# A graph kernel in two passes over the adjacency: first-pass sums built transposed on column halves, the small block of the second pass moved to its start, the closing norms shared out anew

## The chip, the cores and the metric

The kernel runs on one core of one Trainium2 chip. The metric is the device time of one execution in microseconds; lower is better. A stretch of the trace is given in microseconds from the start of the span, which runs from the first to the last instruction.

## The reference

Two graph layers, each followed by a residual and a layer norm. `adj` is a 4096 x 4096 matrix of zeros and ones (1 with probability 1/2048), `x` is 4096 x 64, all float32.

```python
# layer 0 (A = adj, r = relationship_features)
msgs_nbr   = A.T @ (x @ W_nobj + b_nobj)
aggregated = (x @ W_obj + b_obj) + msgs_nbr + (r @ W_rel + b_rel)
scores     = (x @ Wa_w[:d] + (r @ Wa_w[d:]).T + Wa_b) * A
attention  = softmax(scores, axis=1)
attn_agg   = einsum('ij,ik->ik', attention, aggregated)
x = layernorm(x + x @ W_skip + b_skip + attn_agg)
# layer 1
support = x @ weight
mask = adj != 0;  rank = cumsum(mask, axis=1);  deg = rank[:, -1:]
k = minimum(deg, 100);  pos = rank - (deg - k)
w = mask * where(pos > 0, 0.5 ** (k - pos), 0)
x = layernorm(x + w @ support + bias)
```

So the first layer needs every element of `adj` once for the scores and once for `A.T @ y`, and the second layer needs, per row, the ones counted from the right end, with weights that halve from one to the next.

## The kernel before

**First pass (layer 0).** `adj` is read once, as 32 units of 512 rows by 1024 columns (2 MB each): 8 groups of rows `g`, and in each the 4 column ranges `q` = 3, 2, 1, 0. A unit has 4 tiles of 128 rows. For each tile TensorE writes the sums of the two score terms into a PSUM buffer (`zb`, two buffers of 1024 columns, L807), VectorE multiplies by the tile of `adj` and takes the row maximum (L601), GpSimd negates the maximum (L362), and ScalarE takes exp with the row sum (L461). TensorE also accumulates `A.T @ y`: `y` is split into three bf16 parts (`parts`, 3 x 64 columns), and the upper halves of the fp32 words of `adj` are its bf16 values. In the kernel before, a 128 x 128 block of `adj` is the stationary operand and 64 columns of `parts` the moving one (L817), 24 matmuls for each of 8 blocks `b`; the result lies in `acc[q]` with nodes on partitions. When the last group has passed, `combine` (L648) adds `acc[q]` to the kept rows on VectorE, and GpSimd and VectorE make the first layer norm in 8 batches; `shift` (L867) and `save_parts` (L671) put the normed rows into `parts` for the second pass.

**The loads.** SyncE issues them in order. The first 6 units find free room; each later one waits until the unit 4 before it has been read by TensorE (`unit_read`) and by VectorE (`scored`), L271 and L272. Then come the 132 panels of `adj_t` (the transpose): 33 blocks of up to 127 rows times 4 pairs of column groups, panel `j` being 128 rows by 1024 columns (512 KB), with 31 slots. Block 0 had only 32 rows (128 KB).

**Second pass (layer 1).** The blocks `k` are worked from the last to the first, since the ranks count from the right; `PAIR_ORDER` lists (block, pair). For a panel `j`: `count` (L835) multiplies a triangular matrix with the panel and gives, in three PSUM buffers, a number whose ReLU (L499, ScalarE, 2 tiles a panel) is, read as bits, the bf16 weight; `products` (L851) multiplies `parts[k]` with the weights, 6 matmuls on column halves of the array, into `acc`. The running count is carried to the next block of the same pair by a copy of one row (L725, VectorE), which writes into the panel `after` once that panel has landed. `lag(j)` says how many panels `products` runs behind `count` in TensorE's program.

**The end.** For each pair `m` of column groups: ScalarE copies the sums out of PSUM (`save_sums`, L480), TensorE multiplies them by the weight matrix (`multiply_sums`, L875), VectorE adds the kept rows (`last_a`, L681), GpSimd or ScalarE squares (L422, L514), VectorE sums (`last_b`, L634 and L635), ScalarE takes the root (L484), VectorE inverts and polishes it (`last_c`, L694 and L640 to L642), GpSimd or VectorE multiplies (L427, L699), and SyncE stores (L288). The table that ScalarE needs for roots is loaded at L507.

## Time and profile before

| | |
|---|---|
| median of 3 runs | 375.09 us (374.84 to 375.47) |
| the profiled execution | 375.58 us, its span 373.8 us |
| mean granted TensorE clock | 0.984 |
| TensorE, ScalarE, VectorE, GpSimd busy | 89%, 87%, 78%, 38% of the span |
| read from HBM | 137.17 MB |

The time of the profiled execution is 1.8 us longer than its span. An engine's busy share is a mean over stages: first pass about 24 to 192 us, second pass about 192 to 360 us, then the closing norms. Of the transfers, the profile gives the rate in each fortieth of the span.

### The profile page before, as it was taken

How to read it: one execution, taken by the hardware profiler on the slowest of the kernel's cores; microseconds unless marked ns; L12 is line 12 of the kernel's file. 1: busy time of each engine (PE TensorE's matmuls, PEld its weight loads, DVE VectorE, ACT ScalarE, POOL GpSimd, SP SyncE). 2: the span in 40 equal slices, each digit the busy share in tenths (PEclk: the TensorE clock that was granted, in tenths of full speed). 3: DMA queues.
4: the chain of work that ended last, by engine and by line, in shares of the span. 5: the costliest groups of instructions: out<-in, count | busy, mean ns of one | idle time of the engine just before them, and what ended most of it. 6: DMA issues, size and time to landing. Idle time of an engine off the chain costs nothing.

```text
span 373.8 us, 12457 instructions
## 1 busy us (share of the span) xinstructions
PE 334.4 (89%) x4936; PEld 218.4 (58%) x4936; DVE 292.0 (78%) x544; ACT 324.2 (87%) x554; POOL 140.4 (38%) x295
## 2 busy tenths in 40 slices
PE   3998989999989899998859999999999999999970
PEld 3976767677767676766634544444445555555440
DVE  3777989899989899998975788777767676665475
ACT  1668888999898989897897999999999999999861
POOL 5715558511111111111780474647372907000042
PEclk9999999999999999999998999999999999999995
DMA  7999899999999999999999999999999999999213
GB/s 272 416 408 407 302 364 369 412 408 408 406 409 405 408 405 408 408 407 409 407 406 409 409 407 408 409 406 408 408 409 408 405 410 407 407 408 323 78 30 84
DMA packets 40745, 139.02 MB, mean 372 GB/s; under 512 B 6896, under 2 KB 7280, under 8 KB 40688
## 3 DMA queue, kind: packets, MB, share of 16 engines
q1 hardware_dynamic: 40400, 138.00, 94.1%
q8 instruction: 40, 0.66, 0.7%
q10 hardware_dynamic: 288, 0.23, 0.2%
q14 instruction: 17, 0.14, 0.1%
HBM read 137.17 MB, written 1.05 MB: 370 GB/s over the span
## 4 chain that ended last, share of the span: by engine, by line
PE 68%; DMA 15%; DVE 7%; issue 6%; ACT 4%; SPq 0%; DVEq 0%; ACTq 0%
PE acc L817 22%; PE acc L851 15%; PE zb L807 14%; PE zb L835 12%; DMA ahead<-in_adj_t 9%; DMA area_a<-in_adj_t 4%; PE zb L777 4%; DVE scores L601 2%; ACT scores L461 2%; ACT area_z L499 1%; DMA ahead<-in_xr_t 1%; PE zb L867 1%; PE acc L764 1%; DVE ahead L725 1%; DVE ln L634 1%
## 5 line engine op out<-in xcount | busy, mean ns | idle before, releaser
L499 ACT ACTIVATE area_z<-zb,floor 128x512 uint16<-128x512 f32 x264 | 158.2, 715 | 6.4 <-PE zb L835 5.8
L461 ACT ACTIVATE scores<-scores,negmax 128x1024 f32<-128x1024 f32 x128 | 146.4, 1145 | 17.6 <-POOL negmax L362 13.7
L601 DVE CUSTOM_DVE_ANT_0 scores<-area_a,zb 128x1024 f32<-128x1024 f32 x120 | 140.0, 1217 | 11.8 <-PE zb L807 9.0
L817 PEld LDWEIGHTS acc<-parts,area_a 128*128 128x128 bf16 x2880 | 101.4, 98 | 41.0 <-issue 13.0
L817 PE MATMUL acc<-parts,area_a 128*128 128x64 bf16 x2880 | 107.1, 193 | 10.9 <-issue 10.6
L851 PE MATMUL acc<-area_z,parts 128*64 128x512 bf16 x792 | 109.4, 380 | 0.2 <-ACT area_z L499 0.2
L807 PE MATMUL zb<-area_z 128*128 128x512 bf16 x256 | 76.5, 380 | 2.4 <-DVE top L601 1.7
L725 DVE COPY ahead<-area_z 1x1024 uint16<-1x1024 uint16 x64 | 48.9, 769 | 28.1 <-ACT area_z L499 16.3
L725 DVE COPY area_a<-area_z 1x1024 uint16<-1x1024 uint16 x64 | 50.3, 787 | 22.3 <-DMA area_a<-in_adj_t 13.5
L851 PEld LDWEIGHTS acc<-area_z,parts 128*64 128x64 bf16 x792 | 48.7, 109 | 30.3 <-ACT area_z L499 2.4
L362 POOL TENSOR_SCALAR negmax<-top 128x1 f32<-128x1 f32 x116 | 24.2, 209 | 109.1 <-DVE top L601 109.1
L835 PE MATMUL zb<-ahead,rank 128*64 128x512 bf16 (+1 forms) x272 | 45.0, 402 | 5.0 <-DVE ahead L725 2.0
L835 PE MATMUL zb<-area_a,rank 128*64 128x512 bf16 x256 | 41.5, 395 | 0.9 <-DVE area_a L725 0.9
L382 POOL TENSOR_TENSOR ln<-ln,power 128x4 f32<-128x4 f32 x8 | 13.7, 1714 | 55.5 <-DVE ln L635 55.5
L835 PEld LDWEIGHTS zb<-ahead,rank 128*64 128x64 bf16 (+1 forms) x272 | 15.8, 109 | 28.4 <-ACT area_z L499 21.8
L835 PEld LDWEIGHTS zb<-area_a,rank 128*64 128x64 bf16 x256 | 15.4, 107 | 23.4 <-ACT area_z L499 18.1
L461 ACT ACTIVATION_READ_ACCUMULATOR scores<-scores,negmax 128x1 f32 x128 | 23.8, 186 | 0.0
L422 POOL TENSOR_TENSOR scores<-scores 128x512 f32<-128x512 f32 x3 | 3.1, 1039 | 43.1 <-DVE scores L681 43.1
L807 PEld LDWEIGHTS zb<-area_z 128*128 128x128 bf16 x256 | 16.2, 98 | 4.3 <-issue 2.7
L777 PE MATMUL zb<-w_all,ahead 128*128 128x194 f32 x64 | 13.6, 376 | 5.8 <-DMA ahead<-in_xr_t 5.8
L777 PEld LDWEIGHTS zb<-w_all,ahead 128*128 128x128 f32 x64 | 12.7, 223 | 6.0 <-issue 5.8
L601 DVE DVE_READ_ACCUMULATOR2_ANT top<- 128x1 f32 x128 | 10.6, 83 | 0.0
(96 smaller groups left out, 226.2 us busy)
## 6 DMA issues: line engine op xcount, KB each, us to landing
area_a<-in_adj SPq DMA_DIRECT2D x30, 2048.0 KB, 12.6
ahead<-in_adj_t SPq DMA_DIRECT2D x64, 512.0 KB, 15.7
area_a<-in_adj_t SPq DMA_DIRECT2D x64, 512.0 KB, 15.6
ahead<-in_adj SPq DMA_DIRECT2D x2, 2048.0 KB, 15.6
ahead<-in_xr_t SPq DMA_DIRECT2D x4, 512.0 KB, 7.5
out<-rows_kept SPq DMA_DIRECT2D x4, 256.0 KB, 2.6
ahead<-in_adj_t SPq DMA_DIRECT2D x4, 128.0 KB, 15.6
vecs<-in_vecs ACTq DMA_DIRECT2D x1, 161.0 KB, 2.7
```

Of the source, the lines that this page charges most:

```text
L362: nc.gpsimd.tensor_scalar(negmax[:, g * GT + t, q:q + 1], top[:, n % SC:n % SC + 1], -1.0, None, ALU.mult).then_inc(max_ready, 1)
L382: link(nc.gpsimd.tensor_tensor(inv, var, power[:, at], ALU.pow))
L461: nc.scalar.activation(scores[:, n % SC, :], scores[:, n % SC, :], ACT.Exp, bias=negmax[:, g * GT + t, q:q + 1], accum_out=sums[:, g * GT ...
L499: nc.scalar.activation(weights[:, n % RING, :], vb[n % 3], ACT.Relu, bias=floor[:, first:first + 1]).then_inc(w_made, 1)
L601: nc.vector.tensor_tensor_reduce(out=scores[:, n % SC, :], in0=unit_area(g, q)[:, t, :], in1=zb[n % 2][:, :], scale=1.0, scalar=-3.0e38, o ...
L634: yield nc.vector.tensor_reduce(total, square, AX, ALU.add)
L725: nc.vector.tensor_copy(upper_bits(panel(after)[0:1, :]), weights[0:1, 2 * j % RING:2 * j % RING + 2, :].rearrange("p a i -> p (a i)")).th ...
L777: last = mm(proj_bank(p)[:, t % 2, :], xr_t[:, t * P:(t + 1) * P], w_all[:, :], start=n % 2 == 0, stop=True, skip_group_check=True)
L807: last = mm(zb[n % 2][:, h * ZC:(h + 1) * ZC], z_rows[:, row * P:(row + 1) * P], z_cols[:, unit_cols(q, h * ZC, ZC)], start=True, stop=True)
L817: last = mm(acc[q][:, b * D:(b + 1) * D], upper(unit_area(g, q)[:, t, b * P:(b + 1) * P]), parts[:, row + 1, k * D:(k + 1) * D], start=g = ...
L835: last = mm(vb[n % 3][half, :], rank[0:at + rows, int(first), half], upper(panel(j)[0:at + rows, n % 2 * ZC:(n % 2 + 1) * ZC]), start=True ...
L851: last = mm(sums_of(m)[h * D:(h + 1) * D, :], parts[:, k, i * D:(i + 1) * D], weights_bf[:, (2 * j + h) % RING, :], start=k == NB - 1 and ...
```

## The change

First pass: `parts` becomes the stationary operand (64 columns) and 512 columns of `adj` the moving one, the two 512-column halves of a unit on the two column halves of the array, 6 matmuls a tile; the matmuls of L807 are also put on column halves, 4 a tile. The sums then lie transposed in `acc[q]`, and are turned around once at the end: a copy to `turned` (ScalarE for q = 3 and 2, VectorE for 1 and 0), 4 transposes by TensorE (`turn`), then `combine`. Second pass: the small block is now block 32, the first one worked, `adj_t` has a row of zeros ahead, and pairs 0 and 1 run one block ahead of pairs 2 and 3. `lag` is 3, and 1 for the last 10 panels (before: 2 from panel 119). The end: `save_sums` of pairs 0 and 1 go to VectorE, the root becomes one function that gives the inverse root, its table is loaded 40 tiles before the end, squares are shared anew, and the sums are added in place.

```diff
-STEPS = NB + PAIRS - 1
-PAIR_ORDER = [(NB - 1 - (s - m), m) for s in range(STEPS) for m in reversed(range(PAIRS)) if 0 <= s - m < NB]
+PAIR_ORDER = [(NB - 1 - s + m // 2, m) for s in range(NB + 1) for m in range(PAIRS) if 0 <= s - m // 2 < NB]
...
-    return 3 if j < 119 else 2
+    return 3 if j < len(PAIR_ORDER) - 10 else 1
...
-    return (0, 1, FIRST_BLK) if k == 0 else (FIRST_BLK + BLK * (k - 1) - 1, 0, P)
+    return (BLK * k, 0, P) if k < NB - 1 else (BLK * k + 1, 1, N - BLK * k)
...
+            def save_acc(q):
+                act.wait_ge(unit_read, GROUPS * UNITS - q)
+                nc.scalar.activation(acc_copy(q), acc[q][:, :], ACT.Copy).then_inc(acc_saved, 1)
...
+                        if (g, t) == (GROUPS - 1, 1) and q in (1, 2):
+                            save_acc(q + 1)
...
-                if n == TOTAL - 3:
-
-                    nc.scalar.activation(ln[:, 0, 4, :], power[:, :], ACT.Sqrt, scale=-1.0)
+                if n == TOTAL - 40:
+
+                    nc.scalar.activation(ln[:, 0, 4, :], power[:, :], ACT.Abs_reciprocal_sqrt, scale=-1.0)
...
             def combine(q):
                 rows = slice(q * QB, (q + 1) * QB)
-                dve.wait_ge(unit_read, GROUPS * UNITS - q)
+                dve.wait_ge(acc_turned, UNITS - q)
...
-            unit(g + 1, 2, extra=chain([None], combines([3])))
+            unit(g + 1, 2, extra=chain([None] * 3, combines([3])))
...
-            for _ in chain(paced(share_a(1)), combines([2, 1, 0])):
+            for _ in paced(share_a(1)):
                 pass
-
-            jobs = []
+            save_acc(1)
+            save_acc(0)
+            combine(2)
+
+            jobs = [combines([1])]
...
+                if j == PAIR_AT[0, 0] + 1:
+                    save_sums(0)
+                if j == PAIR_AT[0, 1] + 1:
+                    save_sums(1)
...
-                    for t in range(GT):
-                        row = (GROUPS - 1 - g) * GT + t
-                        for k in range(3):
-                            last = mm(acc[q][:, b * D:(b + 1) * D], upper(unit_area(g, q)[:, t, b * P:(b + 1) * P]), parts[:, row + 1, k * D:(k + 1) * D],
-                                      start=g == 0 and b == 0 and t == 0 and k == 0, stop=True, skip_group_check=True)
+                    for k in range(3):
+                        for h in range(2):
+                            last = mm(acc[q][h * D:(h + 1) * D, :], parts[:, row + 1, k * D:(k + 1) * D], upper(unit_area(g, q)[:, t, h * ZC:(h + 1) * ZC]),
+                                      start=g == 0 and t == 0 and k == 0, stop=True, skip_group_check=True)
                 last.then_inc(unit_read, 1)
+
+            def turn(q):
+
+                pe.wait_ge(acc_saved, UNITS - q)
+                for i in range(0, ZC, P):
+                    last = nc.tensor.transpose(acc[q][:, i:i + P], acc_copy(q)[:, i:i + P], identf[:, :])
+                last.then_inc(acc_turned, 1)
...
-                for m in range(2):
-                    if j == TAKE_AT[m] + 1:
-                        multiply_sums(m)
+                if j == PAIR_AT[0, 0] + 3:
+                    multiply_sums(0)
+            multiply_sums(1)
```

On TensorE, where the first pass ends and the second begins, before (L807 score sums, L817 `A.T @ y`, L835 `count`, L867 `shift`, L851 `products`):

```order
L807 MATMUL zb<-area_z 128x512 x2
L817 MATMUL acc<-area_a,parts 128x64 x24
L835 MATMUL zb<-ahead,rank 64x512 x4
L867 MATMUL zb<-x_split,band 64x192 x6
L835 MATMUL zb<-ahead,rank 64x512 x12
L851 MATMUL acc<-area_z,parts 64x512 x6
```

And the same place after the change, from the turn of `acc[2]` on (L825 and L834 are the first pass, L842 is `turn`, L861 `count`, L893 `shift`, L877 `products`; three tiles that repeat the two rows of L825 and L834 are left out):

```order
L842 MATMUL acc<-identf,turned 128x128 x4
L825 MATMUL zb<-area_z 64x512 x4
L834 MATMUL acc<-area_a,parts 64x512 x6
...
L861 MATMUL zb<-ahead,rank 64x512 x4
L893 MATMUL zb<-x_split,band 64x192 x6
L861 MATMUL zb<-ahead,rank 64x512 x4
L842 MATMUL acc<-identf,turned 128x128 x4
L861 MATMUL zb<-ahead,rank 64x512 x8
L842 MATMUL acc<-identf,turned 128x128 x4
L877 MATMUL acc<-area_z,parts 64x512 x6
```

A tile has 10 matmuls where it had 26, and two of the four turns stand between the first counts of the second pass. At its end TensorE's program was, before (L875 is `multiply_sums`):

```order
L875 MATMUL acc<-w_l,scores 128x128 x4
L835 MATMUL zb<-ahead,rank 64x512 x4
L851 MATMUL acc<-area_z,parts 64x512 x6
L835 MATMUL zb<-ahead,rank 64x512 x4
L851 MATMUL acc<-area_z,parts 64x512 x6
L835 MATMUL zb<-ahead,rank 64x512 x4
L851 MATMUL acc<-area_z,parts 64x512 x6
L875 MATMUL acc<-w_l,scores 128x128 x4
L851 MATMUL acc<-area_z,parts 64x512 x12
L875 MATMUL acc<-w_l,scores 128x128 x8
```

And it is, after the change (L901 is `multiply_sums`):

```order
L901 MATMUL acc<-w_l,scores 128x128 x4
L861 MATMUL zb<-ahead,rank 64x512 x4
L877 MATMUL acc<-area_z,parts 64x512 x6
L861 MATMUL zb<-ahead,rank 64x512 x4
L877 MATMUL acc<-area_z,parts 64x512 x6
L901 MATMUL acc<-w_l,scores 128x128 x4
L877 MATMUL acc<-area_z,parts 64x512 x6
L901 MATMUL acc<-w_l,scores 128x128 x8
```

The first two multiplications by the weight matrix stand nearer to the end, and behind the last count one panel's products are left instead of two. ScalarE's program at the end was, before (L499 is a ReLU tile, L480 `save_sums`, L484 the root):

```order
L499 ACTIVATE area_z<-zb,floor 128x512 x252
L480 ACTIVATE scores<-acc 128x512
L499 ACTIVATE area_z<-zb,floor 128x512 x6
L480 ACTIVATE scores<-acc 128x512
L507 ACT_TABLE_LOAD
L507 ACTIVATE ln<-power 128x8
L499 ACTIVATE area_z<-zb,floor 128x512 x2
L480 ACTIVATE scores<-acc 128x512
```

And it is, after the change (L508 ReLU, L484 `save_sums`, L493 the root, L489 a square):

```order
L508 ACTIVATE area_z<-zb,floor 128x512 x221
L513 ACT_TABLE_LOAD
L513 ACTIVATE ln<-power 128x8
L508 ACTIVATE area_z<-zb,floor 128x512 x39
L484 ACTIVATE scores<-acc 128x512 x2
L493 ACTIVATE ln<-ln 128x8
L489 ACTIVATE scores<-rows_kept 128x512
```

Two copies and the table load no longer stand between the last 8 ReLU tiles.

## Rows read from the trace of the kernel before

**Rows 1.** The page: its head, and GB/s in 40 slices.

```profile
span 373.8 us, 12457 instructions
...
GB/s 272 416 408 407 302 364 369 412 408 408 406 409 405 408 405 408 408 407 409 407 406 409 409 407 408 409 406 408 408 409 408 405 410 407 407 408 323 78 30 84
```

**Rows 2.** Waits of VectorE in 200 to 346: us, times, longest.

```profile
DVE area_a L725 <- DMA area_a<-in_adj_t: 13.5, 27, 0.9
DVE ahead L725 <- DMA ahead<-in_adj_t: 11.1, 21, 1.0
```

**Rows 3.** Busy time by stretch; last three columns clock, DMA share, GB/s.

```profile
20.00:45.00 25.00, 21.84 (x452) 16.87 (x451) 20.74 (x43) 19.35 (x33) 9.88 (x28) 1.00 0.94 367
45.00:70.00 25.00, 23.14 (x521) 17.98 (x517) 23.05 (x41) 22.29 (x39) 18.72 (x38) 1.00 1.00 379
193.00:280.00 87.00, 85.16 (x790) 41.22 (x792) 64.01 (x99) 84.97 (x147) 45.76 (x56) 0.98 1.03 408
280.00:345.00 65.00, 63.54 (x553) 35.87 (x551) 43.02 (x64) 61.77 (x102) 17.62 (x23) 1.00 1.02 397
```

**Rows 4.** The same view, where the last loads land.

```profile
350.00:351.00 1.00, 1.00 (x12) 0.36 (x8) 0.14 (x1) 1.00 (x3) 0.00 (x0) 1.00 0.04 12
```

**Rows 5.** Timeline of TensorE, first pass: start, us, what, [idle before].

```profile
29.28 0.73 PE L817 MATMUL acc<-parts,ahead 128*128 128x64 bf16 x19 [1.05 <-issue]
...
30.28 0.86 PE L817 MATMUL acc<-parts,ahead 128*128 128x64 bf16 x24
...
31.41 0.86 PE L817 MATMUL acc<-parts,ahead 128*128 128x64 bf16 x24
...
103.99 0.22 PE L817 MATMUL acc<-parts,area_a 128*128 128x64 bf16 x2 [0.73 <-issue]
110.27 0.31 PE L817 MATMUL acc<-parts,area_a 128*128 128x64 bf16 x5 [0.55 <-issue]
```

**Rows 6.** Timeline of VectorE, tiles 1, 12 and 13 of the first pass.

```profile
24.36 1.22 DVE L601 CUSTOM_DVE_ANT_0 scores<-ahead,zb 128x1024 f32<-128x1024 f32 x1
...
39.33 1.22 DVE L601 CUSTOM_DVE_ANT_0 scores<-area_a,zb 128x1024 f32<-128x1024 f32 x1
...
40.47 1.22 DVE L601 CUSTOM_DVE_ANT_0 scores<-area_a,zb 128x1024 f32<-128x1024 f32 x1
```

**Rows 7.** Timeline of TensorE at the end of the second pass.

```profile
348.54 0.62 PE L835 MATMUL zb<-ahead,rank 128*64 128x512 bf16 x4
348.99 0.81 PE L851 MATMUL acc<-area_z,parts 128*64 128x512 bf16 x6
349.64 0.61 PE L835 MATMUL zb<-ahead,rank 128*64 128x512 bf16 x4
...
352.16 1.16 PE L875 MATMUL acc<-w_l,scores 128*128 128x128 f32 x8
...
359.41 0.84 PE L851 MATMUL acc<-area_z,parts 128*64 128x512 bf16 x6 [0.24 <-ACT area_z L499]
```

**Rows 8.** The page's costliest groups: weight loads of `products`.

```profile
L851 PEld LDWEIGHTS acc<-area_z,parts 128*64 128x64 bf16 x792 | 48.7, 109 | 30.3 <-ACT area_z L499 2.4
```

**Rows 9.** Timeline of ScalarE at the end of the second pass.

```profile
346.47 4.92 ACT L499 ACTIVATE area_z<-zb,floor 128x512 uint16<-128x512 f32 x8 [0.43 <-PE zb L835]
...
356.08 0.60 ACT L480 ACTIVATE scores<-acc 128x512 f32<-128x512 f32 x1
356.70 1.28 ACT L507 ACT_TABLE_LOAD   x1
```

**Rows 10.** Timeline of VectorE from 346 to the end.

```profile
346.69 0.74 DVE L725 COPY ahead<-area_z 1x1024 uint16<-1x1024 uint16 x1 [0.19 <-DMA ahead<-in_adj_t]
...
362.87 1.00 DVE L640 TENSOR_TENSOR ln<-ln 128x8 f32<-128x8 f32 x1
...
370.07 0.69 DVE L699 TENSOR_TENSOR rows_kept<-scores,ln 128x512 f32<-128x512 f32 x1
```

**Rows 11.** Timeline of GpSimd in the same stretch.

```profile
362.80 1.04 POOL L422 TENSOR_TENSOR scores<-scores 128x512 f32<-128x512 f32 x1 [0.90 <-DVE scores L681]
```

134 lines of the change are left out of this document (69 added, 65 removed).

## The prediction

> **What bounds the kernel now.** I read the transfer rate first. It stands at 405 to 410 GB/s in nearly all slices from the eighth to the thirty-sixth [rows 1], which is the rate it never passes for long. So the loads set the time over most of the span, and what counts is where they stand still and how much work lies behind the last of them. The fifth to seventh slices show 302, 364 and 369 GB/s. By stretch that is 367 GB/s in 20 to 45 and 379 in 45 to 70 [rows 3]; against 408 the lost time is 25 x (1 - 367/408) = 2.5 us and 25 x (1 - 379/408) = 1.8 us, together 4.3 us.
>
> Next, who waits for the loads in the second pass: from 200 to 346 VectorE's row copies wait 48 times for a panel to land, 24.6 us together [rows 2]. TensorE and ScalarE are busy 85 of 87 us from 193 to 280 while they work off what has gathered, and from 280 they follow the loads [rows 3]. A panel of 512 KB takes 0.524/408 = 1.285 us to load. TensorE needs 348.54 to 349.64 = 1.10 us a panel, of which 0.45 us is `count` and 0.65 us `products` [rows 7], and ScalarE 4.92/8 x 2 = 1.23 us [rows 9]. So at full backlog a panel is worked in some 1.23 us against 1.285.
>
> Last, the end. Transfers have stopped by about 350.3: 12 GB/s in 350 to 351 [rows 4]. The last products begin at 359.41 and take 0.65 us [rows 7], so they end at 360.1, 9.8 us behind the last landing. VectorE's last instruction ends at 370.07 + 0.69 = 370.8 [rows 10], 10.7 us on; the last store and the end take 3.0 us more, to 373.8 [rows 1].
>
> **The first pass, step by step.** Before, TensorE's tile took 30.28 to 31.41 = 1.13 us [rows 5], VectorE's 39.33 to 40.47 = 1.14 us [rows 6]. Neither alone explains the lost time: 12 tiles ran from 24.36 to 40.47, 16.1 us, where 12 x 1.14 = 13.7. What is late is TensorE's own instruction stream: gaps that wait for nothing in the profile, 1.05 us at 29.28 and again 0.73 and 0.55 at 103.99 and 110.27, 6.3 us apart [rows 5]. In 6.3 us there are some five tiles of 26 matmuls with as many weight loads, about 256 instructions; with equal times of TensorE and VectorE each gap goes through. After the change a tile has 10 matmuls, so the same count of instructions spans 12.8 tiles. The Trainium skill, "Runtime: NRT & Kernel Launch", section on instruction fetch, says that engines refill code in blocks of 256 instructions and that the cost is mostly hidden; the spacing agrees with the trace, the hiding does not (1.05 us at 29.28), and by the page's word nothing would be gained here.
>
> The price of the new tile: 4 matmuls of `count`'s form, 0.45 us, and 6 of `products`' form, 0.65 us [rows 7]; together 1.10 us, 0.03 less than before. So the pace goes to VectorE's 1.14 us. I take one gap in the first 12 tiles: the twelfth ends at 24.36 + 13.7 + 0.9 = 39.0, not 40.47 [rows 6]. It frees the seventh load, so that comes 1.5 us earlier, and 1.0 of the 2.5 us stay. Later units then take 4.6 to 4.8 us against 5.14 us for 2 MB, so I leave 0.2 of the 1.8 us. **Term 1: 3.1 us less.** Bounds: 1.0 (only the pace of single tiles) and 4.3 (all).
>
> The same rows weigh a rule that speaks against this. Six matmuls with 64-column weights pass in 0.65 us [rows 7] though one such load takes 109 ns [rows 8], so the loads are hidden. The Trainium skill, "TensorEngine Tiling (Array Packing)", section Restrictions, says that column tiling switches fast weight load off; were ten loads a tile to show in full at 109 ns [rows 8], a tile would cost 2.2 us.
>
> The added turns: four transposes of fp32 128 x 128 are nearest to one `multiply_sums`, 1.1 us [rows 7]; a copy of 128 x 512 out of PSUM 0.60 us [rows 9]. Four of each add up to 7 us on several engines; two pairs stand in the last units and two between the first counts of the second pass, together perhaps 3 us of delay there, at the least nothing. With the tiles at 1.2 us instead of (40.47 - 24.36)/12 = 1.34, the first pass as a whole ends several microseconds sooner and pays for it. And the loads run on: 31 panels are 40 us of room. I cost the turns at nothing; without that cover they cost 3 us. If the delay were over some ten microseconds, the second pass would no longer catch up with the loads by 345.
>
> **The second pass and its end.** Same panels, same matmuls, but the four panels of 128 KB (0.32 us each) now come first, where the engines have room. Before, four such panels were among the last eight: they land faster than anyone can work. The last landing moves to 350.3 - 3.1 = 347.2 = T. The last six panels are all full now, so they land 1.285 us apart, the first of them at T - 6.4, where panel 126 of before was there when its row copy began at 346.69, 3.6 us ahead of the last [rows 10]. Behind T follow the row copy 0.74 us [rows 10], `count` 0.45, two ReLUs 1.23, and products 0.65, with some 0.5 of hand-overs: T + 3.6. ScalarE no longer has two copies at 0.60 and the table load at 1.28 in this stretch [rows 9]; that load now stands 20 panels earlier and is caught up at 0.05 us or more a panel, nearly. On TensorE both `multiply_sums`, 1.1 us each [rows 7], stand between the last panels: some 0.9 us of them shows. VectorE's two copies stand between its last row copies and are covered by the 1.285 us a panel. So the last products end at T + 4.5 instead of T + 9.8. **Term 2: 5.3 us less.** Bounds: 2.5 (the two copies and the table load alone, 2.48) and 6.2 (nothing between).
>
> **The norms.** From the last products VectorE's chain was 10.7 us. Four inversions of 0.2 us fall away, the order changes. Laid out anew with 0.65 to 0.7 us for each sum, 0.8 to 1.1 for each variance, 0.6 for each polish, and the squares of pairs 2 and 3 on ScalarE, I get 9.4 us, and 10.2 with GpSimd in the way: an 8-element instruction took 1.00 us at 362.87 [rows 10] while GpSimd's product ran from 362.80 to 363.84 [rows 11], and `last_multiply` runs there still. **Term 3: 0.5 us less.** Bounds: 0.5 more and 1.5 less. The last store stays at 3.0 us.
>
> **The sum.** 375.58 - 3.1 - 5.3 - 0.5 = 366.7 us for an execution like the profiled one. That execution was 0.5 us over the median of 375.09, so I say 366.2 us.
>
> **The rivals.**
> - *The starved start stays* (chance 0.13). Another link of the first units (GpSimd's maxima, ScalarE's four score buffers) holds the seventh load where it was. For it: ScalarE needs 1.14 us a tile too. Against: its waits begin after the gaps of TensorE. Terms 2 and 3 alone give 369.3 us.
> - *The end stays long* (0.10). The second pass reaches 345 with a backlog, or the switch of the lag to 1 and the new copies hold TensorE: then only the loads' 3.1 us count, 372.0 us. For it: ScalarE's 1.23 us is near 1.285; against: the waits of [rows 2] begin far before 345.
> - *A better end* (0.09). The rate falls already in the slices 323 and 78 GB/s [rows 1]; if the drain of the last 10 us becomes even and term 3 reaches its bound, some 3.5 us more, 362.7 us.
> - *Nothing comes of it* (0.04): the turns and the later ready sums take back all that the ends give, 375 us.
> - *Slower* (0.06). The column halves do not overlap when `adj` itself streams. A tile then costs 10 x 0.22 = 2.2 us, over the loads' 1.285 us for 512 KB, and the first pass grows by 128 x 0.9 = 117 us, to about 480 us. It decides from 1.35 us a tile on, where 128 x 0.07 eats the 8.9 us. Against: `products` streams different data through both halves and takes 0.65 us for six [rows 7]; for it: no row shows stationary `parts` with words of `adj` moving.
>
> **How the numbers follow.** The forecast has 0.58; its own range, from the middle of its bounds, is 363.5 to 368.8 us. The range from 362.5 to 370.6 us takes in the starved start and most of the better end, and leaves out the long end, no effect and slower, together 0.20. A measurement of this kernel tells about 0.2% (0.8 us) from no change: faster 0.90, the same 0.04, slower 0.06.
>
> **What the changed profile should show.** GB/s near 400 in slices six and seven, and a fifth slice over 340. TensorE's gaps 14 to 15 us apart in the first pass. VectorE waiting for panels well before 250. The last landing at 347, the last products within 5 us of it, about 13 us more to the end. The prediction is wrong if tiles of the first pass cost over 1.2 us on TensorE, if VectorE hardly waits for panels late in the second pass, or if a long gap opens between the last row copy and the first closing sum.

## The result and the profile after

The changed kernel takes 371.16 us (median of 17 executions, 369.52 to 375.18), the kernel before beside it 374.84 us (17, 373.24 to 376.09). The ratio is 0.9928 (interval 0.9905 to 0.9952): 0.7% faster, where 366.2 us, 2.4% below 375.09, was forecast, and outside the range of 362.5 to 370.6 us. The sign was right, the size was not.

The profiled execution took 370.99 us, so it stands for the median. Its page, head and GB/s as in [rows 1], with TensorE's clock, the chain by engine, and what VectorE's row copies wait for:

```profile
span 369.3 us, 8393 instructions
...
PEclk9999999999999999999886999999999999999996
...
GB/s 272 411 406 410 366 395 414 407 408 410 409 410 407 407 408 408 411 408 392 281 409 409 409 409 410 408 407 409 411 408 407 408 409 408 408 408 410 131 2 114
...
PE 49%; ACT 24%; DVE 17%; issue 5%; POOL 4%; DMA 1%; SPq 0%; DVEq 0%
...
L737 DVE COPY ahead<-area_z 1x1024 uint16<-1x1024 uint16 x64 | 49.6, 776 | 22.5 <-ACT area_z L508 22.1
L737 DVE COPY area_a<-area_z 1x1024 uint16<-1x1024 uint16 x64 | 50.3, 788 | 19.1 <-ACT area_z L508 18.3
```

Slices five to seven are filled, 366, 395 and 414 GB/s where 302, 364 and 369 stood [rows 1]. But a new hole, 392 and 281, has opened in slices 19 and 20, at the end of the first pass, and the clock falls behind it. And the last two lines answer to [rows 2]: the row copies no longer wait for a transfer anywhere, only for ScalarE's ReLU. The second pass never catches up with its loads.

The stretches of [rows 3] and [rows 4] again (engines, then clock, DMA share, GB/s):

```profile
20.00:45.00 25.00, 24.26 (x224) 14.62 (x222) 23.11 (x50) 21.44 (x37) 11.29 (x32) 1.00 0.99 393
45.00:70.00 25.00, 24.78 (x218) 12.05 (x216) 24.56 (x43) 23.62 (x41) 18.15 (x38) 1.00 1.02 405
193.00:280.00 87.00, 85.60 (x774) 40.26 (x776) 65.19 (x100) 82.97 (x144) 43.81 (x54) 0.96 1.03 409
280.00:345.00 65.00, 63.85 (x598) 29.94 (x596) 45.92 (x68) 64.03 (x111) 19.37 (x25) 1.00 1.01 402
345.00:346.00 1.00, 1.00 (x12) 0.37 (x8) 0.58 (x2) 1.00 (x2) 0.00 (x0) 1.00 0.40 164
346.00:347.00 1.00, 1.00 (x10) 0.36 (x8) 0.47 (x2) 1.00 (x3) 0.00 (x0) 1.00 0.12 49
```

ScalarE is busy 64.0 of 65 us from 280 to 345 and TensorE 63.9: the engines set the pace there. The last panel has landed by about 346.5, where it was 350.3 [rows 4].

What comes between the passes, on TensorE (start, us, what, idle time before):

```profile
173.28 0.66 PE L842 MATMUL acc<-identf,turned 128*128 128x128 f32 x4 [1.63 <-ACT turned L467]
...
178.51 0.62 PE L825 MATMUL zb<-area_z 128*64 128x512 bf16 x4 [1.13 <-DVE top L606]
...
182.39 1.11 PE L842 MATMUL acc<-identf,turned 128*128 128x128 f32 x4 [2.58 <-ACT turned L467]
183.43 1.06 PE L825 MATMUL zb<-area_z 128*64 128x512 bf16 x4
184.29 1.49 PE L834 MATMUL acc<-area_a,parts 128*64 128x512 bf16 x6
...
193.17 0.64 PE L861 MATMUL zb<-ahead,rank 33*64 33x512 bf16 x2 [1.70 <-ACT area_z L508]
...
198.40 1.34 PE L877 MATMUL acc<-area_z,parts 128*64 128x512 bf16 x6
```

TensorE stands 1.63 and 2.58 us in front of the two turns of the last units, until ScalarE has copied the sums. The copy itself stands in ScalarE's program behind the second exp of the next unit (`save_acc` in the change), and that one waits for VectorE:

```profile
180.62 1.15 ACT L461 ACTIVATE scores<-scores,negmax 128x1024 f32<-128x1024 f32 x1 [0.82 <-DVE negmax L596]
...
181.76 0.57 ACT L467 ACTIVATE turned<-acc 128x512 f32<-128x512 f32 x1
```

So VectorE waits for TensorE, TensorE for ScalarE's copy, and the copy for a tile of VectorE's. Behind the second turn's wait the same four transposes take 1.11 in place of 0.66 us, and six products 1.49 in place of 0.84: that is its lower clock. VectorE, in the same places:

```profile
173.97 0.69 DVE L660 TENSOR_TENSOR rows_kept<-acc,rows_kept 128x512 f32<-128x512 f32 x1 [1.30 <-PE acc L842]
...
176.90 0.42 DVE L639 TENSOR_REDUCE ln<-tmp_b 128x4 f32<-128x256 f32 x1 [0.94 <-POOL tmp_b L377]
...
184.68 1.22 DVE L606 CUSTOM_DVE_ANT_0 scores<-area_a,zb 128x1024 f32<-128x1024 f32 x1 [2.83 <-PE zb L825]
```

With one more wait of 0.47 us these are 5.5 us of standing still on the engine that paces the first pass. What that does to the lead shows at the twelfth tile from the end, after the change and before it:

```profile
167.83 1.22 DVE L606 CUSTOM_DVE_ANT_0 scores<-area_a,zb 128x1024 f32<-128x1024 f32 x1 [0.46 <-ACT scores L461]
```

```profile
174.20 1.22 DVE L601 CUSTOM_DVE_ANT_0 scores<-area_a,zb 128x1024 f32<-128x1024 f32 x1 [1.41 <-PE zb L807]
```

The first pass is 6.4 us ahead there, and its last tile starts at 188.85 where it started at 188.76: nothing of the lead is left. The clock and the transfers through it (same columns as the stretches above):

```profile
176.00:178.00 2.00, 1.38 (x14) 0.51 (x10) 1.10 (x2) 1.24 (x2) 1.84 (x4) 1.00 1.02 229
...
182.00:184.00 2.00, 1.61 (x8) 1.03 (x10) 0.00 (x0) 1.47 (x3) 1.77 (x4) 0.60 1.02 285
184.00:186.00 2.00, 2.00 (x14) 0.82 (x12) 1.30 (x3) 0.00 (x0) 1.76 (x5) 0.55 1.00 397
...
192.00:194.00 2.00, 0.83 (x3) 0.39 (x4) 0.85 (x2) 2.00 (x5) 1.27 (x2) 0.66 1.02 408
194.00:196.00 2.00, 1.88 (x8) 0.73 (x7) 1.78 (x3) 1.48 (x4) 1.03 (x2) 0.50 1.04 412
196.00:198.00 2.00, 1.64 (x7) 0.93 (x8) 1.45 (x3) 1.72 (x4) 0.00 (x0) 0.50 1.01 404
198.00:200.00 2.00, 2.00 (x13) 0.56 (x11) 1.33 (x2) 0.30 (x1) 0.00 (x0) 0.63 1.05 418
```

A granted clock of 0.50 is the level of 1.2 GHz, 1.00 that of 2.4. From 182 to 186, 2 x 2 x (0.40 + 0.45) = 3.4 us lie at the lower level, and from 192 to 200 another 2 x 2 x (0.34 + 0.50 + 0.50 + 0.37) = 6.8 us; worked out the same way, the kernel before has 3.4 us in all. I call this sum **the low clock** of a run: 10.2 us here.

The end, TensorE then ScalarE:

```profile
340.72 2.11 PE L877 MATMUL acc<-area_z,parts 128*64 128x512 bf16 x18
...
351.27 1.16 PE L901 MATMUL acc<-w_l,scores 128*128 128x128 f32 x8
...
355.99 0.84 PE L877 MATMUL acc<-area_z,parts 128*64 128x512 bf16 x6
```

```profile
343.09 8.53 ACT L508 ACTIVATE area_z<-zb,floor 128x512 uint16<-128x512 f32 x14 [0.94 <-PE zb L861]
352.81 2.42 ACT L508 ACTIVATE area_z<-zb,floor 128x512 uint16<-128x512 f32 x4 [1.19 <-PE zb L861]
```

VectorE's last instruction:

```profile
365.31 0.69 DVE L709 TENSOR_TENSOR rows_kept<-rows_kept,ln 128x512 f32<-128x512 f32 x1
```

The last products end at 355.99 + 0.65 = 356.6, 10.1 us behind the last landing; before it was 9.8. Against [rows 7] they come 3.4 us sooner. From there to VectorE's last instruction it is 366.0 - 356.6 = 9.4 us where it was 10.7 [rows 10], and 3.3 us to the end where it was 3.0. So -3.4 - 1.3 + 0.3 = -4.4, and the spans differ by 373.8 - 369.3 = 4.5 us.

### The profile page after: what moved, and what is told of

It is laid out like the page before. It is cut to its first block, busy times and chain, and to the rows that moved or that the text cites. A ratio compares the mean times of both kernels' runs of the same rounds, so it can differ in the third digit from the quotient of the medians.

```text
span 369.3 us, 8393 instructions
## 1 busy us (share of the span) xinstructions
PE 333.9 (90%) x2904; PEld 167.2 (45%) x2904; DVE 293.2 (79%) x544; ACT 321.0 (87%) x555; POOL 139.8 (38%) x294
## 4 chain that ended last, share of the span: by engine, by line
PE 49%; ACT 24%; DVE 17%; issue 5%; POOL 4%; DMA 1%; SPq 0%; DVEq 0%
PE acc L877 23%; ACT scores L461 22%; PE zb L861 17%; DVE scores L606 12%; PE zb L796 4%; POOL rows_kept L355 3%; PE zb L893 1%; DMA ahead<-in_xr_t 1%; PE acc L842 1%; DVE top L606 1%; POOL negmax L364 1%; ACT area_z L508 1%; PE acc L783 1%; PE zb L825 1%; DVE ln L639 1%
## 5 line engine op out<-in xcount | busy, mean ns | idle before, releaser
L508 ACT ACTIVATE area_z<-zb,floor 128x512 uint16<-128x512 f32 x264 | 155.1, 734 | 6.2 <-PE zb L861 6.1
L877 PE MATMUL acc<-area_z,parts 128*64 128x512 bf16 x792 | 107.6, 380 | 0.1
L834 PE MATMUL acc<-area_a,parts 128*64 128x512 bf16 x720 | 103.1, 390 | 0.0
L825 PE MATMUL zb<-area_z 128*64 128x512 bf16 x512 | 79.1, 384 | 8.9 <-DMA area_a<-in_adj 6.2
L834 PEld LDWEIGHTS acc<-area_a,parts 128*64 128x64 bf16 x720 | 43.6, 109 | 36.0 <-issue 0.9
L877 PEld LDWEIGHTS acc<-area_z,parts 128*64 128x64 bf16 x792 | 43.8, 109 | 34.2 <-ACT area_z L508 3.0
L861 PE MATMUL zb<-ahead,rank 128*64 128x512 bf16 (+1 forms) x272 | 44.8, 402 | 3.1 <-ACT area_z L508 1.7
L825 PEld LDWEIGHTS zb<-area_z 128*64 128x64 bf16 x512 | 24.3, 108 | 48.5 <-DVE top L606 21.1
L861 PE MATMUL zb<-area_a,rank 128*64 128x512 bf16 x256 | 41.5, 395 | 1.1 <-ACT area_z L508 1.1
L384 POOL TENSOR_TENSOR ln<-ln,power 128x4 f32<-128x4 f32 x8 | 13.6, 1700 | 54.1 <-DVE ln L640 54.0
L861 PEld LDWEIGHTS zb<-ahead,rank 128*64 128x64 bf16 (+1 forms) x272 | 14.9, 109 | 26.0 <-ACT area_z L508 17.5
L861 PEld LDWEIGHTS zb<-area_a,rank 128*64 128x64 bf16 x256 | 14.0, 108 | 24.6 <-ACT area_z L508 18.6
L424 POOL TENSOR_TENSOR scores<-rows_kept 128x512 f32<-128x512 f32 x2 | 2.1, 1040 | 40.5 <-DVE rows_kept L694 40.5
L796 PEld LDWEIGHTS zb<-w_all,ahead 128*128 128x128 f32 x64 | 13.2, 231 | 6.2 <-issue 6.0
L375 POOL TENSOR_TENSOR tmp_a<-rows_kept,small 128x256 f32<-128x256 f32 x8 | 7.3, 907 | 10.2 <-DVE rows_kept L660 10.2
## 6 DMA issues: line engine op xcount, KB each, us to landing
area_a<-in_adj_t SPq DMA_DIRECT2D x64, 512.0 KB, 15.8
```

Source lines behind the costliest of these rows:

```text
L384: link(nc.gpsimd.tensor_tensor(inv, var, power[:, at], ALU.pow))
L508: nc.scalar.activation(weights[:, n % RING, :], vb[n % 3], ACT.Relu, bias=floor[:, first:first + 1]).then_inc(w_made, 1)
L796: last = mm(proj_bank(p)[:, t % 2, :], xr_t[:, t * P:(t + 1) * P], w_all[:, :], start=n % 2 == 0, stop=True, skip_group_check=True)
L825: last = mm(zb[n % 2][half:half + P // 2, h * ZC:(h + 1) * ZC], z_rows[:, row * P + half:row * P + half + P // 2], z_cols[:, unit_cols(q, ...
L834: last = mm(acc[q][h * D:(h + 1) * D, :], parts[:, row + 1, k * D:(k + 1) * D], upper(unit_area(g, q)[:, t, h * ZC:(h + 1) * ZC]), start=g ...
L861: last = mm(vb[n % 3][half, :], rank[0:at + rows, int(first), half], upper(panel(j)[0:at + rows, n % 2 * ZC:(n % 2 + 1) * ZC]), start=True ...
```

## The experiments

Each time is a median, each ratio is against the kernel before on the same chip, with its interval. Two marks are read in each trace: the start of the first and of the last products of the second pass. Between them lie all 132 panels.

**The parts one by one.** `no_turn` has the changed kernel's first pass without the turns (it leaves out the copies and the transposes, adds the sums as they lie, and puts pair 3's addition back where it was before):

```diff
-                        if (g, t) == (GROUPS - 1, 1) and q in (1, 2):
-                            save_acc(q + 1)
...
-                    if g == GROUPS - 1 and q in (1, 2):
-                        turn(q + 1)
...
-                if j in (1, 3):
-                    turn(1 if j == 1 else 0)
```

> The changed kernel without the four copies and the sixteen transposes; the sums of the first pass are added as they lie (that part of the computation is left out, the same additions run), and pair 3's addition stands where it stood before the change. Theory 'late start' (the second pass is paced by ScalarE and TensorE at 1.155 us a panel from its first products on, and the turns hold its start): first products at about 193 instead of 198.5, the whole 4 to 6 us less than the changed kernel. Theory 'loads' (the loads or the first pass's own pace set the end): under 1 us of difference.

`old_pass1` has the first pass of before and all the rest of the change:

```diff
-                            last = mm(acc[q][h * D:(h + 1) * D, :], parts[:, row + 1, k * D:(k + 1) * D], upper(unit_area(g, q)[:, t, h * ZC:(h + 1) * ZC]),
...
+                            last = mm(acc[q][:, b * D:(b + 1) * D], upper(unit_area(g, q)[:, t, b * P:(b + 1) * P]), parts[:, row + 1, k * D:(k + 1) * D],
...
```

> The changed kernel with the first pass of before (adj stationary, 64 columns moving, no turns), everything else as changed. 'Late start': first products at about 196, 2 us sooner than changed, last landing back at 350; the end is then near the changed kernel's, 0 to 2 us less. 'Loads' (as predicted: the new first pass is worth 3.1 us): 3 us more than the changed kernel.

`only_pass1` is the kernel before with this one edit the other way about, and the turns:

```diff
-                            last = mm(acc[q][:, b * D:(b + 1) * D], upper(unit_area(g, q)[:, t, b * P:(b + 1) * P]), parts[:, row + 1, k * D:(k + 1) * D],
...
+                            last = mm(acc[q][h * D:(h + 1) * D, :], parts[:, row + 1, k * D:(k + 1) * D], upper(unit_area(g, q)[:, t, h * ZC:(h + 1) * ZC]),
...
```

> The kernel before with only the new first pass and its turns; order of blocks, lag and closing norms as before. As predicted: 3.1 us less than before, 371.9. 'Late start': the second pass starts 2 us later, catches up with the loads only near 330, and 1 to 3 us of the earlier loads are left: 372 to 374.

`thin_after` loads only half the columns of each panel but for the first 2 x SLOTS, and works with old data in the rest:

```diff
-                sp.dma_start(panel(j)[at:at + n, :], adj_t[row:row + n, cols]).then_inc(at_loaded[i], 16)
+                cols = slice(cols.start, cols.start + (2 * ZC if j < 2 * SLOTS else ZC))
+                sp.dma_start(panel(j)[at:at + n, 0:cols.stop - cols.start], adj_t[row:row + n, cols]).then_inc(at_loaded[i], 16)
```

> The changed kernel, but from panel 62 on each load of the second pass brings 512 of 1024 columns (the other half keeps what lay there; all engines work as before). 'Late start': the loads do not bound the second pass, so under 1 us less than the changed kernel. 'Loads': the second pass follows the loads, so 3 us less or more.

```
kernel       us       ratio   interval          traced   low clock   first products   last products
no_turn      368.27   0.9849  0.9812 to 0.9885  368.02   13.6        190.85           352.91
old_pass1    373.06   0.9964  0.9940 to 0.9987  374.24   17.0        197.74           358.96
only_pass1   371.88   0.9941  0.9915 to 0.9967  374.03   13.6        200.60           357.62
thin_after   374.22   0.9993  0.9959 to 1.0026  374.24   17.0        198.83           359.23
after        371.16   0.9928  0.9905 to 0.9952  370.99   10.2        198.40           355.99
before       374.46                             375.58    3.4        196.18           359.41
```

The last three columns belong to the traced execution, whose time stands beside them; those of `old_pass1` and `only_pass1` were the slowest of their twelve.

Without the turns the second pass starts 7.5 us earlier and VectorE waits for panels again (29 times, 15.8 us), and 2.9 us are won: the turns do cost something. The first count of the second pass comes at 184.25 in place of 190.13, so it is the turns that hold the end of the first pass. The new first pass alone brings 2.6 us, the rest of the change alone 1.4, both together 3.7. Less to load (`thin_after`) brings nothing, and VectorE waits for no panel in its trace from 200 to 346, so the loads don't bound the changed kernel. That it reads 3 us slower has another cause, seen in the executions: 9 of the changed kernel's 17 have a mean granted clock of 0.976 to 0.979 and take 369.5 to 371.2 us, four have 0.970 and take 372.8 to 373.6, four have 0.963 and take 374.1 to 375.2. Of `thin_after`'s 12, seven have 0.962 or 0.963 (374.1 to 375.5 us) and the one at 0.978 takes 370.24. At equal clock the two are equal; why `thin_after` was at the lower values more often, no run shows. In the kernel before, times and clock (0.978 to 0.987) go together in no such way: there, as `before_warm2` will show, the loads bound.

**Where the start goes.** `late_turn` puts each of the two turns into the middle of the unit that follows, behind its second tile:

```diff
-            unit(g + 1, 2, extra=chain([None] * 3, combines([3])))
-            unit(g + 1, 1, extra=chain(sum_batch(0), sum_batch(1)))
-            unit(g + 1, 0)
+            unit(g + 1, 2)
+            unit(g + 1, 1, extra=chain([None] * 2, combines([3])))
+            work = chain(sum_batch(0), sum_batch(1))
+            unit(g + 1, 0, extra=chain([None] * 2, work))
...
+                    if g == GROUPS - 1 and t == 1 and q in (0, 1):
+                        turn(q + 2)
...
-                    if g == GROUPS - 1 and q in (1, 2):
-                        turn(q + 1)
```

So it also moves VectorE's work for the first two batches of the norm (pair 3's addition and the variances) one unit later.

> The changed kernel with the turns of pairs 3 and 2 put inside the next unit, behind its second tile, where ScalarE's copy is already done, and their additions and the first batches' variances later on VectorE. 'Late start' (turns stall TensorE and with it VectorE, 5.5 us in the last two units): the last tile of the first pass ends 3 to 5 us sooner and the whole takes 2 to 4 us less than the changed kernel (369 to 367 us). If the stall lies in the data (loads of the last units) instead: no difference.

It took 373.75 us, 0.9950 (0.9920 to 0.9980). Its profiled execution was its fastest, 369.99 us:

```profile
184.87 0.64 PE L862 MATMUL zb<-ahead,rank 33*64 33x512 bf16 x4 [1.18 <-DVE top L606]
190.75 0.69 PE L894 MATMUL zb<-x_split,band 128*64 128x192 bf16 x6 [5.25 <-POOL x_split L404]
```

The first count comes at 184.87, 5.3 us sooner than at 190.13, which agrees with `no_turn`: the stalls at the turns are what held it. But the next in line is late then: GpSimd's part of the batch, on which TensorE waits 5.25 us, and the first products start at 197.47, hardly sooner. That lateness is the edit's own: GpSimd can begin the batch at 177.6 in place of 174.7, behind pair 3's addition, waits 3.3 us more for the variance, both moved back, and finishes `x_split` at 190.7 in place of 184.3. So `late_turn` doesn't price a late turn by itself. TensorE is at its lower clock from that wait until 198, and eight of twelve executions have a clock of 0.959 to 0.963.

`small_last` puts the small block back to the end, with the row order of before:

```diff
+FIRST_BLK = N - BLK * (N // BLK)
...
-PAIR_ORDER = [(NB - 1 - s + m // 2, m) for s in range(NB + 1) for m in range(PAIRS) if 0 <= s - m // 2 < NB]
+STEPS = NB + PAIRS - 1
+PAIR_ORDER = [(NB - 1 - (s - m), m) for s in range(STEPS) for m in reversed(range(PAIRS)) if 0 <= s - m < NB]
...
-    return (BLK * k, 0, P) if k < NB - 1 else (BLK * k + 1, 1, N - BLK * k)
+    return (0, 1, FIRST_BLK) if k == 0 else (FIRST_BLK + BLK * (k - 1) - 1, 0, P)
```

> The changed kernel with the block order and the small block of before (small block last, pairs one block apart). As predicted (term 2: four quick panels among the last eight cost about 4 us): 4 us more than the changed kernel. 'Late start' (ScalarE and TensorE pace the whole second pass, so where the small panels stand is nothing to them): within 1.5 us of the changed kernel.

370.99 us, 0.9879 (0.9852 to 0.9907), all six executions at a clock of 0.978. The changed kernel's nine executions at 0.976 to 0.979 have the same median, 370.99. There VectorE does wait for panels 17 times, 10.2 us, and the last products still start at 355.11, 0.9 us sooner. So the order of the blocks, on which term 2 rested, is worth nothing here. It may even cost: `small_last` had none of the lower clocks that eight of the changed kernel's 17 executions had, but six executions don't settle that.

**The clock kept up.** `warm` fills three of TensorE's waits with 54 matmuls of 384 columns whose result nobody reads: 20 before the second turn, 14 before the first count, 20 before the first shift.

```diff
+            def keep_warm(tile, times):
+                for i in range(times):
+                    for half in (0, P // 2):
+                        mm(tile[half:half + P // 2, 0:3 * P], rank[:, 1, half:half + P // 2], band[:, :], start=True, stop=True, skip_group_check=True)
...
+                        if q == 1:
+                            pe.wait_ge(consts, 1)
+                            pe.wait_ge(scored, FIRST_TILES - 5)
+                            keep_warm(half_bank[0], 10)
...
+            pe.wait_ge(scored, FIRST_TILES - 1)
+            keep_warm(half_bank[0], 7)
...
+                if j == 0:
+                    keep_warm(half_bank[3], 10)
```

> The changed kernel with matmuls of no use on TensorE in three of its waits at the pass change (before the turn of pair 2, before the first count, before the first shift), 54 in all. Theory 'clock' (each stretch of 3.4 us at the lower clock after such a wait costs the engine-bound second pass 1.7 us): the half-clock time of the profiled run falls from 10 us to 3 or less, the executions lie closer together, and the median is 2 to 4 us less than the changed kernel's. If the clock is only a by-product: no difference, or 1 us more.

368.65 us, 0.9818 (0.9788 to 0.9849), and the executions lie within 367.62 to 369.02. In front of the second turn TensorE now has, and behind it at full clock:

```profile
180.44 1.82 PE L790 MATMUL zb<-band,rank 128*64 128x384 bf16 x20 [0.86 <-DVE top L606]
182.19 0.66 PE L847 MATMUL acc<-identf,turned 128*128 128x128 f32 x4
```

The low clock is 0, the first products start at 195.76 in place of 198.40, the last at 353.62 in place of 355.99, and VectorE waits for panels again (from 200 to 346: us, times, longest):

```profile
DVE ahead L737 <- DMA ahead<-in_adj_t: 7.0, 13, 1.3
DVE area_a L737 <- DMA area_a<-in_adj_t: 6.5, 13, 0.6
```

`late_turn_warm` has the late turns, the filling before the first count and the first shift, and the table load at the start of the second pass:

```diff
-                if n == TOTAL - 40:
+                if n == 5:
```

> Both of the above (turns inside the next unit; filling matmuls before the first count and the first shift), and the table for the roots loaded behind the sixth ReLU tile, where ScalarE waits, instead of 40 tiles before the end. 'Late start' and 'clock' together: 4 to 7 us less than the changed kernel, 364 to 367 us.

371.38 us, 0.9857 (0.9810 to 0.9903), far from the expected 364 to 367. In its trace (373.55 us, one of its slowest) TensorE still waits 3.51 us for `x_split`, and behind that the low clock is 17.1 us: the filling stands in other places than this wait and did not keep the clock up. The late turns, with VectorE's work moved as in `late_turn`, are no gain over `warm`.

**Is it the clock alone?** The same filling (that before the second turn only where there is one) goes into the kernel before, `old_pass1` and `no_turn`; `warm_tab2` is `warm` with the table load at `n == 5`.

> The kernel before with the filling matmuls before the first count and before the first shift (34 matmuls of no use). Theory 'the loads absorb it' (before, the second pass catches up with the loads, so a slower start costs nothing): clock full throughout, time within 1 us of the kernel before. If the clock costs every kernel alike: 1.7 us less.

> The changed kernel with the filling matmuls of the run 'warm', and the table for the roots loaded behind the sixth ReLU tile instead of 40 tiles before the end. If ScalarE paces the second pass to its end, the table's 1.3 us come off: about 1 us less than 'warm', 367.5 us. If the loads bound the end in 'warm' (VectorE waited for panels 26 times there): no difference.

> The changed kernel with the first pass of before, without turns, and with filling matmuls before the first count and the first shift. With the clock out of the way the first pass's worth shows: the loads land 4 to 5 us later than in 'warm' and bound the end, so 2 to 4 us more than 'warm' (370.5 to 372.5). If the first pass is worth nothing even then: within 0.7 us of 'warm'.

> The changed kernel without the copies and transposes (sums added as they lie, that part left out) and with the same filling matmuls. If the turns cost only through the start of the second pass: its first products come 4 us earlier than in 'warm', the loads then bound the end fully, and the whole is 1 to 2 us less than 'warm' (367). If the 3 us between 'no_turn' and the changed kernel were the clock's alone: equal to 'warm'.

```
kernel            us       ratio   interval          traced   low clock   first products   last products
before_warm2      375.49   1.0022  1.0000 to 1.0043  375.52   0           193.88           359.35
old_pass1_warm2   372.49   0.9965  0.9941 to 0.9990  371.99   3.4         198.49           356.93
warm_tab2         367.99   0.9827  0.9794 to 0.9860  367.99   0           196.16           352.97
no_turn_warm2     368.24   0.9831  0.9797 to 0.9865  368.71   0           190.95           353.66
```

In the kernel before the filling gives nothing although the second pass starts 2.3 us sooner: the loads set its end. With the clock kept up (nearly so in `old_pass1_warm2`), the new first pass is worth 372.49 - 368.65 = 3.8 us, or 4.5 against `warm_tab2`, which also has its table load elsewhere. And the turns cost nothing any more: 368.24 without them, 368.65 and 367.99 with them, at a start 5 us apart.

**The end behind the loads.** `warm_thin` (the loads of `thin_after`, the same data left out), `warm_lag` (the lag lowered in two steps, below) and `warm_lag_mult` (the same lag, and the first closing sum one pair later) all start from `warm_tab2`.

```diff
-    return 3 if j < len(PAIR_ORDER) - 10 else 1
+    return 3 if j < len(PAIR_ORDER) - 16 else 2 if j < len(PAIR_ORDER) - 4 else 1
```

> The run 'warm_tab2' with half of each panel's columns left unloaded from panel 62 on (all engines work as before). If the loads bound the end once the clock is up: 1.5 to 3 us less than 'warm_tab2' (365 to 366.5), the last waits of VectorE for panels gone. If ScalarE and TensorE bound it there too: within 0.5 us.

> The run 'warm_tab2' with the lag going 3, 2, 1 at 16 and 4 panels before the end instead of 3, 1 at 10. If the three products in a row at the switch (ScalarE idle 0.9 us) are part of the late end: 0.5 to 1 us less than 'warm_tab2'. If the loads alone hold it: no difference.

> As 'warm_lag', and the first multiplication by the weight matrix stands behind the next count instead of ahead of it (ScalarE idle 1.2 us there). If ScalarE's wait for the last but one count is part of the late end: another 0.5 to 0.8 us less than 'warm_lag'; else no difference.

They took 367.76, 367.52 and 367.99 us (0.9826, 0.9815 and 0.9821), which no interval tells from `warm_tab2`. Of the two outcomes named for `warm_thin`, a gain of 1.5 to 3 us or none over 0.5, the second came. In its trace (370.31 us, its slowest execution) no panel is waited for and the panels take 355.29 - 199.22 = 156.1 us, hardly less than the 156.8 of `warm_tab2`: with the clock kept up the loads and the engines are so near each other that the engines alone hold nearly the same time. In `warm_lag` the panels take 352.63 - 197.30 = 155.3 us from first to last products, 1.5 us less than in `warm_tab2` and 2.3 us less than in the changed kernel, but it started 1.5 us later than `warm`.

The last three put the new lag into `warm` (`warm_lag_only`) and into `no_turn_warm2` (`no_turn_warm_lag`); `no_turn_warm_lag_end` also multiplies both first closing sums behind the last products:

```diff
-                if j == PAIR_AT[0, 0] + 3:
-                    multiply_sums(0)
-            multiply_sums(1)
             while done < len(PAIR_ORDER):
                 products(done)
                 done += 1
+            multiply_sums(0)
+            multiply_sums(1)
```

> Clock kept up, the table load where the changed kernel has it, and the lag taken down from 3 to 2 sixteen pairs before the end and to 1 four before it. Theory that the start of the second pass and two stops of ScalarE in the last ten panels (1.1 us at the switch of the lag, 1.2 us at the first closing sum) set the time: first products at 195.8, then 155.3 us to the last ones (as in warm_lag), so they start at 351.1 to 352.4 and the time is 366.0 to 367.3 us. Rival, that the loads set the end here whatever the engines do: as warm, 368.6 us.

> As no_turn_warm2 (sums of the first pass added as they lie, no copies and transposes), with the lag lowered in two steps. The second pass has engine time to spare here and follows the loads. If the stop of ScalarE at the switch of the lag is what puts the last products 6.2 us behind the last landing in place of 4.5, they come 1.1 us sooner: 367.1 us. If the landing alone counts: as no_turn_warm2, 368.2 us.

> The same, and both closing sums of the first halves are multiplied behind the last products in place of between the last panels. Last products 1.2 us (ScalarE's stop) to 2.3 us (both multiplications) sooner than in no_turn_warm_lag, about 4.5 us behind the last landing; the norms start later by as much, so the time itself may stay at 367 to 368.5 us. Rival: the last products don't come sooner, then the stops were only slack.

`warm_lag_only` took 367.99 us (0.9808, 0.9781 to 0.9836), between the two expectations. In its trace (369.26 us, its slowest execution) the first products start at 196.77 and VectorE waits for panels 22 times, so the loads still hold it in part, and the lag brings no more than 0.7 us. The other two settle what lies behind the last landing, which is by about 347.5 in `no_turn_warm2` and both of these. `no_turn_warm2`, ScalarE, then the last products of TensorE:

```profile
340.75 8.54 ACT L506 ACTIVATE area_z<-zb,floor 128x512 uint16<-128x512 f32 x14 [1.13 <-PE zb L860]
350.49 2.42 ACT L506 ACTIVATE area_z<-zb,floor 128x512 uint16<-128x512 f32 x4 [1.20 <-PE zb L860]
```

```profile
353.66 0.84 PE L876 MATMUL acc<-area_z,parts 128*64 128x512 bf16 x6
```

`no_turn_warm_lag` and `no_turn_warm_lag_end`, the last products:

```profile
352.80 0.84 PE L876 MATMUL acc<-area_z,parts 128*64 128x512 bf16 x6
```

```profile
351.81 0.84 PE L876 MATMUL acc<-area_z,parts 128*64 128x512 bf16 x6 [0.48 <-ACT area_z L506]
```

With 0.65 us for them, they end 6.8, 6.0 and 5.0 us behind the landing: 0.9 us go with ScalarE's stop at the switch of the lag, 1.0 with the closing sums between the last panels. The landings lie up to 0.3 us to either side of 347.5, so each of these differences is good to about half a microsecond. The times are 368.24, 367.92 and 369.71 us: late multiplications give more back at the norms than they win, 1.8 us in all.

## Why the prediction was right or wrong

**The step that failed** is the one that said "I cost the turns at nothing", because "the first pass as a whole ends several microseconds sooner and pays for it", and with it that the second pass follows the loads to the end. The end of the first pass did not move: ScalarE's first ReLU behind its last exponential starts at 192.46 in place of 192.37, and the first products at 198.40 in place of 196.18. I had put "perhaps 3 us of delay" on the turns, and a lead of "several microseconds" against it. The lead was there, 6.4 us at the twelfth tile from the end. What ate it is 5.5 us of VectorE's time in the last two units, because TensorE waits in its own order for ScalarE's copy, ScalarE for VectorE's tile and VectorE for TensorE; and then the lower clock, 10.2 us of it in place of 3.4, which the forecast did not have at all. Without the turns the time is 368.27, inside the range: they cost 2.9 us, as it happens the 3 us that I gave them "without that cover". The room of "some ten microseconds" was wrong too. The last panel lands at 346.5, the last products can start 353.66 - 347.5 = 6.2 us behind it (`no_turn_warm2`), at 352.7, and the engines need 355.99 - 198.40 = 157.6 us for the panels; so by this estimate the first products must start by 195.1. Even the start of before, 196.18, would have been too late.

By the spans of the traces the whole miss adds up. The forecast execution has a span of 364.9 us: the last landing at 347.2, 4.5 us to the end of the last products, 13.2 to the end. The changed kernel has 346.5, 10.1 and 12.7, so -0.7 + 5.6 - 0.5 = 4.4 us more. `no_turn_warm2`, where neither turns nor clock are in the way, has about 347.5, 6.8 and 12.6, so 0.3 + 2.3 - 0.6 = 2.0 us more. The 2.3 us are term 2's own error; the 2.4 us between the two kernels go with the turns and the clock.

The length of that stretch orders the runs. It is 157.6 us in the changed kernel, 157.0 in `only_pass1`, 157.7 in `small_last`, 157.9 in `warm`: the engines' own time, near the 156.1 of `warm_thin`, which waits for no load and has its table load (1.28 us) ahead of it. It is longer for one of two reasons. Where the start is early enough, 163.2 before and 162.1 in `no_turn`, the loads hold the end. Where the low clock reaches far into the stretch, it is the clock: `thin_after` has it until about 206.5, and takes 160.4 us without one wait for a panel. The changed kernel, with neither, is late by its start.

**Term 1** (the loads 3.1 us sooner) was right and rather small. VectorE's thirteenth tile starts at 39.21, forecast 39.0; slices six and seven are at 395 and 414; the last landing is 3.8 us sooner. The reason held as well: TensorE's gaps that wait for nothing [rows 5] are gone, not 14 to 15 us apart as I wrote; in `only_pass1` they are gone too, and in `old_pass1`, with 26 matmuls a tile again, 23 of them make 11.4 us from 24 to 170. And the column halves do overlap while `adj` streams; TensorE, two tiles:

```profile
101.43 0.84 PE L834 MATMUL acc<-area_a,parts 128*64 128x512 bf16 x6
102.11 0.60 PE L825 MATMUL zb<-area_z 128*64 128x512 bf16 x4
102.54 0.85 PE L834 MATMUL acc<-area_a,parts 128*64 128x512 bf16 x6
```

Six matmuls of the new form take 0.68 us and four of `count`'s form 0.43, a tile 102.54 - 101.43 = 1.11 us against the 1.10 forecast, so the rule of the Trainium skill that I weighed ("TensorEngine Tiling (Array Packing)", Restrictions) costs nothing here. But what is won for the loads counts only where they bound: 3.8 to 4.5 us with the clock kept up (`old_pass1_warm2` against `warm`, `warm_tab2`), 1.9 us without (`old_pass1` against the changed kernel).

**Term 2** (5.3 us at the end) was wrong. The last products came 10.1 us behind the landing, not 4.5. Its premise, panels landing just in time, never came about; and `small_last` shows that the order of the blocks gave nothing in the changed kernel; with the clock kept up, where the loads hold the end again, no run has tried it. Nor do four panels of 128 KB cost only 0.32 us each: the rate of 174 to 184, 277 GB/s against 408, loses 3.2 us, and in `small_last`, where they come last, 174 to 184 has no such hole. Its size was off too. Where the premise does hold (`no_turn_warm2`) it is 6.8 us: 0.9 for the switch of the lag, which I had left out, and 1.0 for the two closing sums, where I had put 0.9. With these taken out 5.0 remain, against the 3.6 of my sum; the other 1.4 us I haven't placed.

**Term 3** (0.5 us at the norms) was too careful: 1.3 us. The collision with GpSimd is there, 1.03 us at 364.05 where 0.17 is usual, but the chain is shorter than I laid it out.

**The rivals.** What happened is "The end stays long", 372.0 us at 0.10, with the reason given there, "a backlog at 345"; its 372.0 left out the norms. I had argued against it with VectorE's waits far before 345 in [rows 2]. Those waits told of the kernel before and its start; a lead that is eaten in one place shows nowhere in the old trace.

**What else could it be?** Not the loads (`thin_after` at equal clock), not the small block's place (`small_last`), not the table load (`warm_tab2`: 0.7 us at most). That the turns and the clock act together is shown, not how they divide: `no_turn` at 13.6 us of low clock and `no_turn_warm2` at none are equal, since the loads hold both.

## What to carry to other kernels

A change that makes the bounding resource faster is worth only what the next one allows: write down, for both, the time at which the stretch starts and how long it needs by itself, here 157.6 us of engine time from the first products against loads that end at 347. Copies and transposes put between two phases are priced by who waits in order behind them, and by TensorE's clock after the waits, not by their own length. Fifty-odd matmuls for nobody in those waits (`warm`, 368.65 us, and with the lag in two steps 367.5 to 368.0) made the fastest complete kernels of this study.

## What the hardware showed unexpectedly

Ahead of the lower clock stood waits of TensorE for other engines, none over 2.6 us (1.63, 1.13 and 2.58 before it fell at about 182, 0.90 and 1.70 where it fell again, in 192 to 194), with short bursts of work between; in it transposes took 1.11 in place of 0.66 us. The Trainium skill ("TensorE: Matmul & The Clock Gate", Loop structure matters more than you think) shows it there with long waits for transfers; here these waits were for ScalarE and VectorE. The cost depends on who bounds: each 0.007 to 0.008 of mean clock goes with some 1.8 us in the changed kernel, and with nothing in the kernel before.

The four panels of 128 KB, first in the changed kernel, drag the rate to 229 GB/s in 176 to 178 with the DMA engines' share at 1.02: small in bytes, not in time. `small_last` has 401 GB/s in the same stretch and the low rate at its end, 248 GB/s in 340 to 342 where the changed kernel has 397.

The gaps of TensorE in the first pass [rows 5] went with the instructions, 12457 before and 8393 after; the instruction queue moved 24 packets where it had been 40. The Trainium skill ("Runtime: NRT & Kernel Launch", section on instruction fetch) has such cost mostly hidden: at 10 matmuls a tile the trace agrees, at 26 it doesn't. That the gaps are instruction fetch is argued from their spacing and the packets; no run separates it from another cost of the number of instructions.
